# Sample 0's LoRA rows gathered from an unscaled table, and the last sample's second half done chunk by chunk

### What is the reference?

```python
c = conv1d(x, weight, groups=4, taps=9, pad=4)           # per sample (128, 2048)
c = c + (cond @ c_weight.T)[:, :, None] + bias_c[None, :, None]
y = einsum('bsd,od->bso', c, ffn_weight) + ffn_bias       # 2048 x 2048 dense
seg = searchsorted(starts, arange(32), side='right') - 1  # starts = 0, 2, 4, 6
a = clip(seg - 1, 0, 2)
lo = (c @ A[a].T) @ B[a].T                                # rank 16
out = x + y + where(seg > 0, lo, 0)                       # (32, 128, 2048)
```

### Which lines change?

Sample 0's table. Once the last rows of `bst` have landed, the unscaled `bst` is written to a second table in HBM, behind the loads of samples 2 and 3 in SyncE's order and ahead of the residual loads of sample 0. GpSimd waits for that write and gathers sample 0's rows into `bsel`. TensorE takes one matmul for each chunk in place of three, the first two at tile 10 of chunk 3 in place of tile 6. `tt0`, `b_mask` and their instructions go, and the second half of sample 0's residual moves from `bsel` to `xsp`.

The end. The last sample's second half runs chunk 2 over all 16 tiles, then chunk 3, and each chunk is stored by itself.

```diff
+            sp.wait_ge(s_bst, 16 * (len(LORA_ROWS) * ADAPTERS + 3))
+            sp.dma_start(first_d.rearrange("(a p) s -> p a s", p=P),
+                         bst[:].rearrange("p (a s) -> p a s", a=ADAPTERS)).then_inc(s_first, 16)
             sp.wait_ge(yl_ready, GROUPS)
             for h in range(2):
                 sp.dma_start(residual(0, h), xr_d[0, :, half(h)]).then_inc(s_xr[h], 16)
...
-            sp.wait_ge(evac, 4 * N)
-            sp.dma_start(out_d[N - 1, :, half(1)], residual(N - 1, 1)).then_inc(s_store[1], 16)
+            for c in (2, 3):
+                sp.wait_ge(evac, 4 * (N - 1) + c + 1)
+                sp.dma_start(out_d[N - 1, :, c * CHUNK:(c + 1) * CHUNK],
+                             residual(N - 1, 1)[:, (c - 2) * CHUNK:(c - 1) * CHUNK]).then_inc(s_store[1], 16)
...
+            def gather_b(n, rows=table_d):
+
+                if not isinstance(n, int) or n > 0:
+                    pool.wait_ge(out_done, 4 * n)
+                nc.gpsimd.tensor_copy(row_n[:], row_i[:, bass.ds(n, 1)])
+                nc.gpsimd.drain()
+                pool.indirect_dma_start(bsel[:], None, rows,
+                                        bass.IndirectOffsetOnAxis(ap=row_n[:], axis=0)).then_inc(s_bsel, 16)
+
+            pool.wait_ge(rows_ready, 1)
+            pool.wait_ge(s_first, 16)
+            gather_b(0, first_d)
...
-                            copy_t_first()
+                            copy_t(0)
...
                     act.wait_ge(s_store[0], 16)
+                    act.wait_ge(s_store[1], 16)
...
-            for a in range(ADAPTERS):
-                link(nc.vector.tensor_scalar(b_mask[:, :, a], lmask[:, a, :], pack[:, ROWSEL_O:ROWSEL_O + 1],
-                                             pack[:, BSEL_O + a:BSEL_O + a + 1], ALU.mult, ALU.add))
...
-                        lora_first([0, 1])
+                        lora(0, [0, 1])
...
             def lora(n, chunks):
 
                 pe.wait_ge(tt_ready, n + 1)
-                pe.wait_ge(s_bsel, 16 * n)
+                pe.wait_ge(s_bsel, 16 * n + 16)
...
+                    if last_one and i == KT:
+                        for k in range(KT):
+                            dense(par, [2], False, k)
+                            if k == KT // 2:
+                                transpose_t(n)
+                            if k == KT - 3:
+                                lora(n, [0, 1])
+                        lora(n, [2])
+                        for k in range(KT):
+                            dense(par, [3], False, k)
+                        lora(n, [3])
+                        return
...
-            dense_first(3, {15: SPREAD_W[3]}, lora_at=6)
-            lora_first([2, 3])
+            dense_first(3, {15: SPREAD_W[3]}, lora_at=10)
+            lora(0, [2, 3])
```

More of the change, by code:

```diff
@@ L76, with build @@
 NIDX_O = EYE_O + P
-ROWSEL_O = NIDX_O + N
-BSEL_O = ROWSEL_O + 1
-ROWBASE_O = BSEL_O + ADAPTERS
+ROWBASE_O = NIDX_O + N
 ROWSTEP_O = ROWBASE_O + 1
 PACK = ROWSTEP_O + ADAPTERS
-def build(nc, xq_d, xr_d, wt_d, g_d, pack_d, la_d, lb_d, starts_d, bscr_d, table_d, out_d):
+def build(nc, xq_d, xr_d, wt_d, g_d, pack_d, la_d, lb_d, starts_d, bscr_d, table_d, first_d, out_d):
     from contextlib import ExitStack
@@ L113, in build @@
         tt = sb("tt", [P, P], BF16)
-        tt0 = sb("tt0", [P, ADAPTERS, P], BF16)
         eye = sb("eye", [P, P], BF16)
@@ L121, in build @@
         lmask = sb("lmask", [P, ADAPTERS, N], F32)
-        b_mask = sb("b_mask", [P, N, ADAPTERS], F32)
         starts = sb("starts", [P, STARTS], I32)
@@ L226, in build @@
         s_table = sem("s_table")
+        s_first = sem("s_first")
         s_bsel = sem("s_bsel")
@@ L257, in residual @@
             if isinstance(n, int) and n == 0:
-                return yy_mem[:, 0:UNIT] if h == 0 else bsel[:].bitcast(F32)
+                return yy_mem[:, 0:UNIT] if h == 0 else xsp[:, 1].rearrange("p s c t -> p (s c t)").bitcast(F32)
             return wst[:, (UNITS + h) * UNIT:(UNITS + h + 1) * UNIT]
@@ L348, in _ @@
                 step(n, n % 2)
-            sp.wait_ge(evac, 4 * N)
-            sp.dma_start(out_d[N - 1, :, half(1)], residual(N - 1, 1)).then_inc(s_store[1], 16)
+            for c in (2, 3):
+                sp.wait_ge(evac, 4 * (N - 1) + c + 1)
+                sp.dma_start(out_d[N - 1, :, c * CHUNK:(c + 1) * CHUNK],
+                             residual(N - 1, 1)[:, (c - 2) * CHUNK:(c - 1) * CHUNK]).then_inc(s_store[1], 16)
             sp.wait_ge(s_store[0], 16 * N)
-            sp.wait_ge(s_store[1], 16 * N)
+            sp.wait_ge(s_store[1], 16 * N + 16)
         @block.gpsimd
@@ L400, in spread_x_max @@
                 nc.gpsimd.partition_all_reduce(amax[:, c:c + 1], xmax[:], P, RMAX).then_inc(amax_ready, 1)
[L402 to L410, removed]
             pool.wait_ge(s_table, 16)
-            pool.wait_ge(s_store[1], 16)
             gather_b(1)
@@ L465, in copy_t @@
                 nc.scalar.activation(tt[:], tt_ps[:, 0:P], ACT.Identity).then_inc(tt_ready, 1)
-            def copy_t_first():
-                act.wait_ge(tt_done, 1)
-                for a in range(ADAPTERS):
-                    m = b_mask[:, 0:1, a:a + 1].rearrange("p n a -> p (n a)")
-                    last = nc.scalar.activation(tt0[:, a], tt_ps[:, 0:P], ACT.Identity, scale=m)
-                last.then_inc(tt_ready, 1)
             bst4 = bst[:].rearrange("p (a j s) -> p a j s", a=ADAPTERS, j=CHUNKS)
@@ L1086, in step @@
                 convs, t_at, lora_at = ([15, 20, 24, 27], 25, 30) if first else ([7, 15, 20, 26], 23, 28)
+                last_one = isinstance(n, int) and n == N - 1
                 for i in range(2 * KT):
@@ L1157 @@
     pack[:, EYE_O:NIDX_O] = np.eye(P, dtype=f32)
-    pack[:, NIDX_O:ROWSEL_O] = np.arange(N, dtype=f32)
-    pack[:BIAS_ROW, ROWSEL_O] = 1.0
-    pack[BIAS_ROW:BIAS_ROW + 3, BSEL_O] = 1.0
+    pack[:, NIDX_O:ROWBASE_O] = np.arange(N, dtype=f32)
     pack[:BIAS_ROW, ROWBASE_O] = P - 1
@@ L1183 @@
     table = nc.dram_tensor("b_rows_table", (ADAPTERS * P, L), BF16, kind="Internal").ap()
-    build(nc, *aps, bscr, table, out)
+    first = nc.dram_tensor("b_rows_first", (ADAPTERS * P, L), BF16, kind="Internal").ap()
+    build(nc, *aps, bscr, table, first, out)
     r = run_bass_kernel_spmd(nc, [arrays], core_ids=[0])
```

### What does the profiler show before the change?

The page is one execution under the profiler, slowest core; times in us unless marked ns, Lnnn a source line. Parts: engine busy times, 40 slices in busy tenths (PEclk is TensorE's granted clock), DMA queues, the critical chain, the costliest instruction groups (busy, mean ns, idle before and its releaser), DMA issues.

```text
span 1597.7 us, 23470 instructions
## 1 busy us (share of the span) xinstructions
PE 1586.9 (99%) x8876; PEld 812.6 (51%) x8876; DVE 1029.2 (64%) x2023; ACT 377.9 (24%) x482; POOL 111.1 (7%) x138
## 2 busy tenths in 40 slices
PE   8999999999999999999999999999999999999998
PEld 6545555555555555555455555555555555555554
DVE  7897766666756566665667666657565666665641
ACT  3772222121222122222122121212221212121210
POOL 1100000000000000000000000000000000000000
PEclk9999999999999999999999999999999999999999
DMA  9523112221122221122221122211222211222211
GB/s 396 189 110 130 53 63 92 92 92 54 60 71 92 92 92 52 53 79 92 92 87 43 54 92 92 92 62 57 65 92 92 92 53 54 77 92 92 66 53 40
DMA packets 32965, 139.39 MB, mean 87 GB/s; under 512 B 4144, under 2 KB 6448, under 8 KB 27824
## 3 DMA queue, kind: packets, MB, share of 16 engines
q1 hardware_dynamic: 27904, 121.69, 20.8%
q0 software_dynamic: 4464, 16.25, 4.3%
q10 hardware_dynamic: 576, 1.16, 0.2%
HBM read 103.36 MB, written 35.73 MB: 87 GB/s over the span
## 4 chain that ended last, share of the span: by engine, by line
PE 94%; DVE 4%; ACT 1%; issue 1%; DMA 0%; DVEq 0%; ACTq 0%
PE out_ps L1013 27%; PE out_ps L1019 27%; PE out_ps L1015 27%; PE conv_ps L993 10%; PE out_ps L1073 2%; DVE wst L714 1%; DVE wbound L696 1%; ACT wst L507 0%; PE t_ps L1006 0%; DMA xsp<-in_g 0%; PE t_ps L1008 0%; ACT out_ps L497 0%; DVE yt_mem L670 0%; DVE amax L599 0%; DVE asel L734 0%
## 5 line engine op out<-in xcount | busy, mean ns | idle before, releaser
L1013 PE MATMUL out_ps<-wst,yt_mem 128*128 128x512 f16 x1984 | 588.9, 378 | 1.0 <-DVE yy_mem L724 0.8
L1015 PE MATMUL out_ps<-wst,yt_mem 128*128 128x512 f16 x1984 | 589.3, 378 | 0.0
L1019 PE MATMUL out_ps<-wst,yt_mem 128*128 128x512 f16 x1984 | 588.7, 378 | 0.0
L678 DVE SCALAR_TENSOR_TENSOR yy_mem<-yy_mem,yb 128x256 f32<-128x256 f32 x240 | 105.6, 481 | 363.2 <-ACT yy_mem L444 363.2
L1015 PEld LDWEIGHTS out_ps<-wst,yt_mem 128*128 128x128 f16 x1984 | 192.3, 97 | 235.4
L1019 PEld LDWEIGHTS out_ps<-wst,yt_mem 128*128 128x128 f16 x1984 | 158.5, 97 | 175.6
L1013 PEld LDWEIGHTS out_ps<-wst,yt_mem 128*128 128x128 f16 x1984 | 160.5, 97 | 155.3 <-issue 1.2
L662 DVE SCALAR_TENSOR_TENSOR xsp<-yy_mem,scl,xsp 128x1024 f16<-128x1024 f32 x120 | 153.8, 1282 | 96.0 <-ACT xsp L437 96.0
L444 ACT ACTIVATE yy_mem<-conv_ps,es 128x512 f32<-128x512 f32 x120 | 82.5, 688 | 545.1 <-PE conv_ps L993 545.1
L437 ACT ACTIVATE xsp<-yy_mem,scl 128x1024 f16<-128x1024 f32 x120 | 137.8, 1148 | 281.5 <-DVE yy_mem L658 281.5
L993 PE MATMUL conv_ps<-xsp,g_sp 128*128 128x256 f16 x1440 | 176.6, 272 | 0.0
(11 more groups left out here) (111 smaller groups left out, 823.3 us busy)
## 6 DMA issues: line engine op xcount, KB each, us to landing
xq<-in_xq SPq DMA_DIRECT2D x32, 1026.5 KB, 6.7
wst<-in_xr SPq DMA_DIRECT2D x62, 512.0 KB, 4.0
out<-wst SPq DMA_DIRECT2D x62, 512.0 KB, 2.7
wst<-in_wt SPq DMA_DIRECT2D x8, 2048.0 KB, 32.6
b_rows_table<-bst SPq DMA_DIRECT2D x1, 1536.0 KB, 6.9
bst<-b_parts_scratch SPq DMA_DIRECT2D x18, 64.0 KB, 2.6
xsp<-in_g SPq DMA_DIRECT2D x1, 768.0 KB, 5.2
b_parts_scratch<-bst SPq DMA_DIRECT2D x1, 588.0 KB, 15.7
```

Of the source, the lines that this page charges most:

```text
L678: link(nc.vector.scalar_tensor_tensor(ys[:, i * PAIRS:(i + 1) * PAIRS], yt32[:, 0:PAIRS], b, yt32[:, PAIRS:J], ALU.add, op))
L1013: nc.tensor.matmul(out_ps[:, c, :], yh, w_part(c, k, 0), start=(k == 0), stop=False)
L1015: nc.tensor.matmul(out_ps[:, c, :], yh, w_part(c, k, 1), start=False, stop=False)
L1019: nc.tensor.matmul(out_ps[:, c, :], yl, w_part(c, k, 0), start=False, stop=False)
```

### How fast was the old version?

| what | value |
|---|---|
| median of 3 runs | 1600.39 us (1599.13 to 1600.75) |
| the profiled execution | 1599.46 us, span 1597.7 us |
| TensorE (matmuls) | 1586.9 us busy, 99% |
| VectorE | 1029.2 us, 64% |
| ScalarE | 377.9 us, 24% |
| granted clock | 1.00 of full speed over the whole span |
| chain that ended last | TensorE 94%, VectorE 4%, ScalarE 1%, issue 1% |
| DMA share, 78 to 86 us | 0.85, 0.96, 1.00, 0.99 in stretches of 2 us, at 330 to 386 GB/s |
| DMA share, 86 to 88 and 88 to 90 us | 0.25 and 0.00 |

### What happened to the run time?

The kernel needs nearly the same time, 0.47% more.

The changed kernel takes 1607.86 us (median of 5 runs, 1607.64 to 1608.14) against 1600.39 us before (5 runs, 1599.13 to 1601.48). The ratio is 1.0047, with a 95% interval of 1.0036 to 1.0058: slower by 7.5 us. The profiled execution took 1607.67 us, with a span of 1605.9 us, 8.2 us longer than the span before, and a mean granted clock of 0.997.

What follows compares the result with a forecast made beforehand. TensorE, busy 99% of the span, was taken as the bound. 1600.4 us + 4.8 for the later spread - 0.8 at the end = 1604.4; with 0.5 allowed for the clock, forecast 1604.9 us, range 1601.3 to 1609.

Steps and rivals of the forecast that it cites:

- Stall forecast and place of it: At tile 10 of chunk 3, TensorE stalls about 5.5 us; the spread and then step 1 move some 4.8 us later.
- VectorE's 0.6 us of slack: After the stall: the prediction claimed nothing later has slack, as all of it follows TensorE.
- Landing of the rows: Sample 0's table written near 88.4 us, gather issued 1.1 us later and landing in 4.4: rows in place near 93.9.
- The reason named for the late table: Table's store stands behind 2 MB of sample loads; 3.6 MB up to its end make about 10 us.
- The clock: After TensorE's idle time a lower granted clock may follow, which no row shows; 0.5 us allowed on average.
- The end: Last evacuation covers one chunk, 0.7 us in place of 1.41, and its store is half: 0.5 to 1 us saved.
- The rival that it would not be slower: Store and gather slip between loads, landing by 88 to 90 us: 1599.8 to 1601; chances: within 0.2% 0.28, faster 0.04.

### Why was the prediction right, and which of its terms were off?

**The main cause.** Sample 0's LoRA rows now come through HBM: a store of 1.5 MB, then a gather. They land at 96.0 us, while TensorE wants them at 89.4 us, in the middle of the last chunk of sample 0. TensorE stands idle for about 6.8 us and then runs at half clock to about 101.5 us. With the same store and gather kept, but the LoRA matmuls moved behind the chunk, TensorE waited about 1.1 us at full clock and the kernel took 1601.0 us, against 1607.9 us with the change and 1600.4 us before. The wait in that place is the loss, with the lower clock that it brings.

**How the time adds up.** The spread of chunk 3's maximum (the matmuls that hand it to VectorE over all partitions) stands on TensorE behind the wait, and VectorE's scale, the evacuation and step 1 stand behind the spread. From the kernel before to the changed one, the spread moved from 93.94 to 103.55 us. Of these 9.6 us, 1.0 us was there before the change acts at all (chunk 3 begins that much later in this execution). The other 8.6 are 6.8 us idle, plus 2.7 us of lower clock, minus 0.9 us for four matmuls fewer (each 0.22 us). VectorE took up 0.6 us of it: before, a weight split kept it from the spread's result, which it took up 1.06 us behind the spread's start, and now 0.42 us. The end gave back 0.7 us by the trace. So 8.6 - 0.6 - 0.7 = 7.3 us, against 7.5 us between the medians. (The 1.0 us stays out of this sum, as the median before, 1600.39 us, also lies 0.9 us above its profiled execution; for the changed kernel the two agree within 0.2 us.)

**Stall forecast and place of it: right.** The forecast was 1604.9 us (1601.3 to 1609): TensorE would wait at tile 10, all later work would move with it, and the end would save 0.5 to 1 us. Each of these was seen: step 1 moved by 9.0 us and the last store by 8.5 us. The time came out in the range, but the loss was forecast at 4.8 + 0.5 - 0.8 = 4.5 us and measured at 7.5. The landing adds 1.1 us and the clock 2.2; VectorE's 0.6 us of slack, which the forecast did not have, takes some of it back.

**Landing of the rows: mis-sized.** The forecast let the table land at 88.4 us and the rows at 93.9, and so a stall of 5.5 us. Measured, less the 1.0 us by which this execution ran late, the table landed at 89.5 and the rows at 95.0, 1.1 us later; and 0.1 us lay between the landing and the first matmul. That gives 6.8 us. The reason named for the late table was right: stored ahead of the two sample loads it landed in 6.4 us, and behind them in 11.6 us. The 1.1 us from the start of the index copy to the gather's issue, and the 4.4 us of the gather, were as for sample 1 in the kernel before.

**The clock: foreseen as a risk, sized too small.** The forecast allowed 0.5 us on average for a lower clock after the idle time. It fell to 0.50 of full speed (1.2 GHz) while TensorE was idle and stayed there until about 101.5 us: ten half tiles took 6.72 us. With 30 matmuls of no use filling the stall the clock stayed at 1.00, the same ten took 4.45 us, and the kernel took 1605.4 us in place of 1607.9 although the rows landed no earlier. With 0.4 us on the two LoRA matmuls ahead of the ten (0.43 us each at half clock, 0.21 at full) the price is 2.7 us; the 2.2 us that the forecast lacked are most of its distance from the result. By the Trainium skill, page "TensorE: Matmul & The Clock Gate", section "HAM oscillation — how this bites in real kernels", a wait for a DMA between matmuls puts the array back to its lower clock, so that the next tiles start cold; by that rule, the trace agrees, with 0.50 behind a wait of about 6.8 us. Behind the wait of about 1.1 us it stayed at 1.00.

**The end: right.** An estimate of 0.5 to 1 us was given, from an evacuation of one chunk in place of two and half a store. In the changed kernel the end gave 0.7 us. With the change of the end alone it gave 0.7 us as well (0.44 up to the last store's issue, 0.3 in its landing), and the kernel took 1599.5 us against 1600.4 us; that difference is within its interval.

**The rival that it would not be slower.** The strongest way against the forecast was that store and gather slip in between the loads and land by 88 to 90 us. Even with the store put ahead of the loads they didn't: the table landed at 86.3 us, but the gather now met 3 MB of loads and took 7.9 us in place of 4.4, so the rows landed at 95.4; TensorE still waited about 4.7 us and the kernel took 1605.0 us. The Trainium skill, page "DMA: Bandwidth & Descriptors", section "Queues, rings and completion order", says that each DMA engine takes packets in turn from all rows that have work for it; by that rule, the trace agrees from the gather's first packet on, at 92.3 us: from 92.5 to 94.5 us GpSimd's queue had 51.2% of the engines and SyncE's 49.7%. But that first packet came 4.7 us after the issue, against 2.1 us in the changed kernel, and most of the 3.5 us more lies there; its cause stays open.

### What carries over to other kernels?

Before a matmul's operand is replaced by one that travels through HBM, add up the chain to its landing from the queue's state at that hour (here 11.6 us for a store behind 2 MB of loads, 1.1 us to issue, 4.4 us for the gather, or 7.9 beside loads) and place the wait behind all work that doesn't need it, above all behind what another engine is waiting for. A wait of several microseconds on TensorE costs more than its length: here 6.8 us idle brought 2.7 us more at half the clock. The engine that the profile names behind an idle time is not always the one that was waited for; read from the code which semaphores the instruction has, and look whether the named one fits. Count too whether the trace has every matmul that the code issues: here the first one behind the wait was missing, which made the stall look 0.4 us longer.

### What did the runs show that had not been expected?

The granted clock also varies at the start of the kernel. TensorE's first matmuls end in a wait for the first load (1.2 to 1.4 us in the six profiles). In two profiles, of the kernel before and of the end alone, the clock stayed at 1.00 there; in the other four, all of kernels with sample 0's change, it fell to 0.50 for a while. It doesn't always do so there: 3 of 10 runs of the kernel with the LoRA matmuls behind the chunk had a mean clock of 1.000. The stretches of two kernels whose instructions on TensorE are the same up to there, first the kernel before and then the one with the LoRA matmuls behind the chunk:

```profile
11.00:12.00 1.00, 1.00 (x6) 0.89 (x5) 0.96 (x7) 0.81 (x1) 0.00 (x0) 1.00 1.17 461
```

```profile
11.00:12.00 1.00, 1.00 (x4) 0.82 (x3) 0.95 (x7) 0.84 (x1) 0.00 (x0) 0.50 0.79 334
```

By 24 us the second was 2.4 us behind (its first dense matmul started at 23.76 us against 21.32). It and the kernel with the store first had a second such stretch, from 42.0 to 45.4 us, though TensorE had no idle time on record in the 10 us ahead of it:

```profile
42.00:44.00 2.00, 2.00 (x6) 1.64 (x6) 1.95 (x2) 1.15 (x1) 0.00 (x0) 0.51 1.00 426
```

That cost 1.7 us more: sample 1's convolution took 12.30 us against 10.62. So a wait just ahead is not the only thing that a low clock follows. That the one behind the stall belongs to the stall rests on the filled stall, where it was absent.

Within one kernel the mean clock varies too, and the times go with it. Of the kernel before, 9 runs of 25 with a mean granted clock of 1.000 took 1599.08 to 1599.53 us, and 5 with 0.996 took 1601.36 to 1601.73 us. Compared at a mean clock of 1.000 (medians: before 1599.26, end alone 1598.38 in 3 runs, LoRA matmuls behind the chunk 1598.57 in 3 runs), the end saves 0.9 us and the gathered rows with the wait in a good place cost 0.2 us. These are few runs, the end's 0.9 us is more than the 0.7 of the traces, and what sets the clock in the first 46 us was not tried.
